# A decoder layer on eight cores: the first v chunk ahead of the second q and k, halved gate and output products, routed values written by ScalarE, eight exponential slots

## What was changed

- Units: the first v chunk and its two units come ahead of the second q and k chunks, in loading, splitting and use.
- Exponential slots: 8 for 4; the second four lie in v1, free once the second batch's last local values are done.
- hT, gate_logits and ffn come in two steps of 128 channels. The channels of h are stored quad by quad, so that the first half is complete after two quads, and the weights are permuted on the host to match.
- fv is no longer summed with its bias on VectorE and copied by GpSimd: ScalarE scales it by rstd straight into v_wide. Its bias is added per channel as h_t is copied, since the attention weights of a row sum to one.
- norm2 goes from VectorE to GpSimd, and the addition of EPS to the variance from GpSimd to VectorE.
- All five step lists are written anew. In the second batch VectorE has fq, squares, fk where it had fq, fk, squares.

```diff
-MP_SLOTS = 4
+MP_TILE, MP_SLOTS = 4, 8
...
-UNITS = [("q", 0, 0), ("k", 0, 0), ("q", 1, 0), ("k", 1, 0), ("v", 0, 0), ("v", 1, 0),
+UNITS = [("q", 0, 0), ("k", 0, 0), ("v", 0, 0), ("v", 1, 0), ("q", 1, 0), ("k", 1, 0),
          ("q", 2, 0), ("k", 2, 0), ("v", 0, 1), ("v", 1, 1), ("q", 3, 0), ("k", 3, 0)]
...
 ORDER = {
     "tensor": """
-        warm:0:8 warm:0:3 warm:0:1 warm:0:2 warm:0:5 warm:0:0 unit:0:0 warm:0:7 warm:0:6 warm:0:4 unit:0:1 unit:0:2
-        unit:0:3 unit:0:4 unit:0:5 unit:0:6 unit:0:7 scores:0:0 scores:0:1 unit:0:10 unit:0:8 unit:0:9 scores:0:2
+        warm:0:0 warm:0:6 warm:0:4 warm:0:2 warm:0:8 warm:0:5 warm:0:7 unit:0:0 warm:0:3 unit:0:1 unit:0:2 unit:0:3
+        unit:0:4 unit:0:5 unit:0:6 scores:0:0 scores:0:1 unit:0:7 unit:0:10 unit:0:8 warm:0:1 scores:0:2 scores:0:3
...
-        m_scores:1:5 m_again:1:1 m_scores:1:6 m_scores:1:7 m_turn:1:2 m_back:0:2 m_values:1:0 m_again:1:2 m_back:0:3
-        m_again:1:3 m_turn:1:3 m_again:1:4 m_back:1:0 hT:0:0 m_values:1:1 m_again:1:5 gate_logits:0:0 m_again:1:6
-        m_back:1:1 m_values:1:2 m_again:1:7 ffn:0:0 m_values:1:3 m_back:1:2 warm_again:0:21 m_back:1:3 hT:1:0 warm:0:9
-        warm:0:10 gate_logits:1:0 warm:0:11 warm_again:0:23 ffn:1:0 warm_again:0:19
+        m_scores:1:6 hT:0:0 m_turn:1:2 m_scores:1:7 m_again:1:2 m_values:1:0 m_back:0:2 m_turn:1:3 m_again:1:3
+        m_back:0:3 m_again:1:4 m_again:1:5 gate_logits:0:0 hT:0:1 m_back:1:0 m_values:1:1 gate_logits:0:1 m_again:1:6
+        m_again:1:7 m_back:1:1 ffn:0:0 ffn:0:1 m_values:1:2 m_values:1:3 m_back:1:2 m_back:1:3 warm_again:0:21 hT:1:0
+        hT:1:1 gate_logits:1:0 gate_logits:1:1 warm_again:0:23 ffn:1:0 warm:0:9 ffn:1:1 warm_again:0:19 warm:0:11
+        warm:0:10
...
     "vector": """
-        norm1:1:0 m_max:0:4 cross_norm:1:1 z2:1:0 z2:1:1 x2T:1:0 x2T:1:1 m_max:0:5 norm2:1:0 fq:1:0 fk:1:0 squares:1:0
-        newton:1:0 scaled:1:0 fkT:1:0 m_max:0:6 fqT:1:0 m_max:0:7 fv:1:0 m_back:0:0 m_max:1:0 m_max:1:1 m_max:1:2
+        cross_norm:1:1 norm1:1:0 m_max:0:4 z2:1:0 z2:1:1 x2T:1:0 x2T:1:1 m_max:0:5 fq:1:0 squares:1:0 fk:1:0 newton:1:0
+        scaled:1:0 fkT:1:0 m_max:0:6 fqT:1:0 m_max:0:7 m_back:0:0 m_max:1:0 m_max:1:1 m_max:1:2 m_back:0:1 m_max:1:3
...
+        def prob_slot(n):
+
+            s = n % MP_SLOTS
+            if s < MP_TILE:
+                return m_probs[:, s, :]
+            at = (s - MP_TILE) % 2 * BANK
+            return v1[:, (s - MP_TILE) // 2, at:at + BANK]
...
                 def inverse_std(n, b):
-                    pool.wait_ge(moments_done[n], b + 1)
-                    nc.gpsimd.tensor_scalar(var_eps[:, n, :], moments[:, n, :, 1], EPS, None, ALU.add)\
-                        .then_inc(var_done[n], 1)
                     pool.wait_ge(var_done[n], b + 1)
...
+                    elif name == "norm2":
...
+                        pool.wait_ge(moments_done[1], b + 1)
+                        pool.wait_ge(rstd_done[1], b + 1)
+                        for t in range(T):
+                            ins = nc.gpsimd.tensor_scalar(x2_kept[:, b % X2_SLOTS, t, :], z[:, 1, t, :], moments[:, 1, t, 0:1],
+                                                          rstd[:, 1, t:t + 1], ALU.subtract, ALU.mult)
+                        ins.then_inc(layer_done[1], 1)
...
-                    elif name == "v_copy":
-
-                        pool.wait_ge(v_wide_cleared, b + 1)
-                        pool.wait_ge(fv_done, b + 1)
-                        nc.gpsimd.tensor_copy(v_wide[b][:, :, :, 0:D3], by_head(fv)).then_inc(v_wide_done, 1)
...
                     elif name == "hT":
 
-                        pe.wait_ge(h_rows_done, (b + 1) * QUADS)
-                        transposed(step, h_rows)
...
+                        pe.wait_ge(h_rows_done, b * QUADS + (i + 1) * (QUADS // KC))
                         bank = ring.take(pe, *step)
                         for t in range(T):
...
+                            ins = nc.tensor.transpose(bank[:, t * P:(t + 1) * P], h_rows[:, t, i * P:(i + 1) * P], ident[:, :])
                         ins.then_inc(ring.filled(*step), 1)
...
+                    elif name in ("gate_logits", "ffn"):
...
+                        pe.wait_ge(h_t_done, b * KC + i + 1)
+                        if i == 0:
+                            ring.take(pe, name, b, 0)
+                        bank = ring.bank(name, b, 0)
+                        width, at = (NG, C) if name == "gate_logits" else (C, 0)
+                        for t in range(T):
+                            ins = nc.tensor.matmul(bank[:, t * width:(t + 1) * width], h_t[:, i, t * P:(t + 1) * P],
+                                                   wp_gate[:, i, at:at + width], start=(i == 0 and t == 0),
+                                                   stop=(i == KC - 1), skip_group_check=True)
+                        if i == KC - 1:
+                            ins.then_inc(ring.filled(name, b, 0), 1)
...
+                    elif name == "fv":
+
+                        act.wait_ge(rstd_done[1], b + 1)
+                        act.wait_ge(v_wide_cleared, b + 1)
+                        act.wait_ge(*ring.is_ready(*step))
+                        for t in range(T):
+                            ins = nc.scalar.activation(
+                                v_wide[b][:, t, :, 0:D3], both(ring.bank(*step))[:, t, :].rearrange("p (h d) -> p h d", d=D3),
+                                ACT.Identity, scale=rstd[:, 1, t:t + 1])
+                        ins.then_inc(v_wide_done, 1)
...
                             if n >= MP_SLOTS:
                                 before = divmod(n - MP_SLOTS, H3)
                                 act.wait_ge(*ring.is_ready("m_values", before[0], before[1] // 4))
-                            nc.scalar.activation(m_probs[:, n % MP_SLOTS, :], ring.bank("m_again", b, m)[:, :], ACT.Exp)\
+                            elif n >= MP_TILE:
+                                act.wait_ge(*ring.is_ready("values", B - 1, PAIRS - 1))
+                            nc.scalar.activation(prob_slot(n), ring.bank("m_again", b, m)[:, :], ACT.Exp)\
                                 .then_inc(m_exp_done, 1)
...
-                        copy(h_t[:, :, :], step, h_t_done)
+                        act.wait_ge(*ring.is_ready(*step))
+                        nc.scalar.activation(h_t[:, i, :], ring.bank(*step)[:, 0:N], ACT.Identity,
+                                             bias=column["fbv"][:, i:i + 1]).then_inc(h_t_done, 1)
...
+                        nc.vector.tensor_scalar(var_eps[:, 2, t:t + 1], moments[:, 2, t, 1:2], EPS, None, ALU.add)\
+                            .then_inc(var_done[2], 1)
```

More of the change, by code:

```diff
@@ L90 @@
[L90 to L99, removed]
@@ L105 @@
[L105 removed]
+        warm:0:0 warm:0:6 warm:0:4 warm:0:2 warm:0:8 warm:0:5 warm:0:7 unit:0:0 warm:0:3 unit:0:1 unit:0:2 unit:0:3
+        unit:0:4 unit:0:5 unit:0:6 scores:0:0 scores:0:1 unit:0:7 unit:0:10 unit:0:8 warm:0:1 scores:0:2 scores:0:3
+        turn:0:0 unit:0:9 unit:0:11 turn:0:1 scores:0:4 scores:0:5 unit:1:0 unit:1:1 turn:0:2 unit:1:4 values:0:0
+        values:0:1 scores:0:6 turn:0:3 unit:1:5 y:0:0 unit:1:6 y:0:1 values:0:2 values:0:3 scores:0:7 turn:0:4 unit:1:7
@@ new lines @@
+        unit:1:2 turn:0:5 y:0:2 unit:1:3 unit:1:10 y:0:3 values:0:4 values:0:5 turn:0:6 fold_bias:0:0 turn:0:7
+        scores:1:0 scores:1:1 scores:1:2 scores:1:3 values:0:6 values:0:7 y:0:4 y:0:5 turn:1:0 y:0:6 fold:0:0 unit:1:8
+        turn:1:1 y:0:7 brow:0:0 unit:1:9 x1T:0:0 x1T:0:1 unit:1:11 g:0:0 xv:0:0 cross_scores:0:0 values:1:0 values:1:1
+        cross_turn:0:0 cross_scores:0:1 cross_values:0:0 turn:1:2 cross_turn:0:1 scores:1:4 scores:1:5 scores:1:6
+        x2T:0:0 turn:1:3 cross_values:0:1 y:1:0 y:1:1 values:1:2 values:1:3 scores:1:7 x2T:0:1 turn:1:4 fq:0:0 fk:0:0
@@ L110 @@
[L110 to L114, removed]
@@ L120 @@
-        newton:1:0 scaled:1:0 fkT:1:0 m_max:0:6 fqT:1:0 m_max:0:7 fv:1:0 m_back:0:0 m_max:1:0 m_max:1:1 m_max:1:2
-        m_back:0:1 m_max:1:3 m_max:1:4 m_max:1:5 m_max:1:6 m_max:1:7 m_back:0:2 m_back:0:3 m_back:1:0 gate:0:0
-        m_back:1:1 factor:0:0 sum3:0:0 m_back:1:2 m_back:1:3 sum3:0:1 norm3:0:0 norm3:0:1 gate:1:0 factor:1:0 sum3:1:0
-        sum3:1:1 norm3:1:0 norm3:1:1
+        xT:0:0 split:0:0 split:0:1 unit:0:0 unit:0:1 split:0:2 split:0:3 split:0:4 split:0:5 split:0:6 split:0:7
+        unit:0:4 unit:0:5 unit:0:6 split:0:8 mask:0:0 unit:0:7 norm:0:0 mask:0:1 unit:0:10 norm:0:1 split:0:9 mask:0:2
@@ new lines @@
+        mask:0:3 norm:0:2 soft:0:0 unit:0:11 xT:1:0 mask:0:4 unit:1:0 norm:0:3 mask:0:5 unit:1:1 unit:1:4 split_out:0:0
+        values:0:0 values:0:1 mask:0:6 unit:1:5 soft:0:1 norm:0:4 unit:1:6 norm:0:5 values:0:2 values:0:3 mask:0:7
+        center:0:0 unit:1:7 norm:0:6 soft:0:2 norm:0:7 split_out:0:1 values:0:4 unit:1:10 values:0:5 fold_bias:0:0
+        mask:1:0 mask:1:1 norm:1:0 mask:1:2 values:0:6 norm:1:1 mask:1:3 values:0:7 fold:0:0 split:0:10 norm:1:2
```

(111 more changed lines are left out.)

61 lines of the change are left out of this document (27 added, 34 removed).

## What the kernel has to compute

```python
x = layernorm(x + local_attention(x, W_qkv, W_out))         # window 128, look back 1, RoPE, softmax
x = layernorm(x + softmax((x Wq + bq)(ctx Wk + bk)^T / 16) (ctx Wv + bv))
q, k, v = heads(x Wq.T + bq), heads(x Wk.T + bk), heads(x Wv.T + bv)      # 16 heads of 16
q = (q / norm(q) + query_embedding) * softplus(temperature)
h = softmax(q k^T / 4) v                                    # per head, then side by side: (N, 256)
gates = softmax(h @ Wr.T + br)                              # 15; the 3 highest are kept, times 3
sw = softmax(h @ Ws.T + bs)                                 # 2
factor = 2 * sw[0] * (sw[0] + sw[1]) + 2 * sw[1] * 3 * top3(gates)
x = layernorm(x + (h * factor) @ Wp.T + bp)
```

## Baseline

| | before |
|---|---|
| time, median of 3 | 179.76 us |
| profiled execution: its own time | 179.0 us |
| its span on the slowest core, and over all cores | 177.2 us, 173.9 to 177.2 us |
| TensorE matmul busy | 163.1 us (92%) |
| VectorE busy | 133.9 us (76%) |
| ScalarE busy | 103.7 us (58%) |
| GpSimd busy | 69.6 us (39%) |
| granted TensorE clock, mean of each core | 0.972 to 0.995 |

### Its profile

One profiled execution on the slowest core, in us unless ns is written; L12 is line 12 of the kernel. 1 busy time (PEld: TensorE's weight loads), 2 busy tenths in 40 slices (PEclk: granted clock), 3 DMA queues, 4 the chain that ended last, 5 costly groups with the idle time before them and its releaser, 6 DMA issues.

```text
span 177.2 us, 4013 instructions; the slowest of 8 cores (173.9 to 177.2 us)
## 1 busy us (share of the span) xinstructions
PE 163.1 (92%) x1280; PEld 128.1 (72%) x1280; DVE 133.9 (76%) x421; ACT 103.7 (58%) x301; POOL 69.6 (39%) x120
## 2 busy tenths in 40 slices
PE   7859999999999999999999999998999887999870
PEld 2549887899889787999878898885685543566540
DVE  0389999989589848577768896399889686926783
ACT  3333609996579268649678776343638563786200
POOL 3056555899916313347942566010152100000303
PEclk9996999999999699999999999999999999999996
DMA  4896447727984000330310005826051896000011
GB/s 139 183 344 224 122 117 244 209 83 156 275 273 108 0 0 6 86 93 0 79 43 0 6 0 97 201 39 143 5 122 13 157 184 129 2 5 0 17 48 59
DMA packets 12949, 17.77 MB, mean 100 GB/s; under 512 B 1088, under 2 KB 8064, under 8 KB 12928
## 3 DMA queue, kind: packets, MB, share of 16 engines
q1 hardware_dynamic: 12928, 17.51, 39.0%
HBM read 8.56 MB, written 0.52 MB: 51 GB/s over the span
## 4 chain that ended last, share of the span: by engine, by line
PE 74%; DMA 9%; DVE 7%; SPq 5%; ACT 2%; issue 2%; POOL 1%; POOLq 0%; DVEq 0%; ACTq 0%
PE bank L684 13%; PE bank L640 7%; PE bank L694 7%; PE y_bank L745 7%; PE bank L717 6%; PE bank L729 5%; DMA h_rows<-in_w_qkv 4%; PE bank L706 4%; PE bank L704 3%; PE bank L900 3%; SPq L443 3%; DMA fk_parts<-wqkv_low 2%; PE bank L834 2%; PE bank L886 2%; PE bank L731 2%; DMA wqkv_high<-m_row 2%
## 5 line engine op out<-in xcount | busy, mean ns | idle before, releaser
L564 POOL TENSOR_SCALAR probs<-probs,row_inv 128x128 f32<-128x128 f32 x64 | 27.4, 448 | 20.4 <-DVE row_inv L1290 20.2
L993 ACT ACTIVATE probs<-scores,neg_max 128x128 f32<-128x128 f32 x64 | 28.5, 452 | 6.7 <-DVE neg_max L1281 4.9
L556 POOL TENSOR_TENSOR qk_rot<-qk_rot,rope_sin 128x512 f32<-128x512 f32 x16 | 23.9, 1503 | 11.4 <-DVE rope_sin L1269 11.3
L1281 DVE CUSTOM_DVE_ANT_0 scores<-bank,mask_s 128x128 f32<-128x128 f32 x64 | 19.4, 352 | 4.8 <-ACT probs L993 4.2
L1299 DVE TENSOR_REDUCE m_max<-bank 128x2 f32<-128x512 f32 x32 | 20.1, 681 | 3.3 <-PE bank L868 3.3
L1119 ACT ACTIVATE m_probs<-bank 128x512 f32<-128x512 f32 x32 | 17.0, 603 | 3.5 <-PE bank L886 2.1
L684 PE MATMUL bank<-x_t_high,wqkv_high 128*128 128x256 f32 x64 | 14.6, 311 | 2.3 <-DVE wqkv_low L1208 1.8
L1005 ACT ACTIVATE probs_t<-bank 128x384 f32<-128x384 f32 x32 | 13.8, 485 | 1.7 <-PE bank L717 1.6
L655 PE MATMUL y_bank<-warm_tile 128*128 128x512 bf16 x44 | 13.9, 448 | 1.0 <-POOL warm_tile L533 1.0
L684 PEld LDWEIGHTS bank<-x_t_high,wqkv_high 128*128 128x128 f32 x64 | 10.7, 203 | 4.5 <-DVE wqkv_low L1208 3.4
L717 PE MATMUL bank<-ident,probs 128*128 128x128 f32 x96 | 13.5, 276 | 0.0
(11 more groups left out here) (232 smaller groups left out, 409.3 us busy)
## 6 DMA issues: line engine op xcount, KB each, us to landing
qk_t<-qk_rot SPq DMA_DIRECT2D x16, 256.0 KB, 3.7
wqkv_high<-wqkv_low SPq DMA_DIRECT2D x8, 256.0 KB, 4.6
v<-in_w_qkv SPq DMA_DIRECT2D x2, 512.0 KB, 9.1
m_probs<-in_w_out SPq DMA_DIRECT2D x1, 1024.0 KB, 8.7
fk_parts<-wqkv_low SPq DMA_DIRECT2D x4, 256.0 KB, 4.2
fq_parts<-wqkv_low SPq DMA_DIRECT2D x4, 256.0 KB, 3.7
cross_ws<-in_cross_w SPq DMA_DIRECT2D x1, 768.0 KB, 9.6
x_kept<-in_routed_w SPq DMA_DIRECT2D x1, 768.0 KB, 8.8
```

The costliest lines, as they stand in the source:

```text
L556: nc.gpsimd.tensor_tensor(tile, tile, both(rope_sin[n % 2]), ALU.add).then_inc(rot_done, 1)
L564: ins = nc.gpsimd.tensor_scalar(tile, tile, row_inv[:, n % STAT_SLOTS, t:t + 1], 1.0, ALU.mult, ALU.mult)
L993: ins = nc.scalar.activation(probs[:, n % P_SLOTS, lo:hi], scores[:, n % S_SLOTS, lo:hi], ACT.Exp, bias=neg_max[:, at, t:t + 1], scale=-1. ...
L1281: ins = nc.vector.tensor_tensor_reduce(out=scores[:, n % S_SLOTS, lo:hi], in0=ring.bank("scores", b, h)[:, lo:hi], in1=mask_s[:, (1 - t) * ...
```

## A guess before measuring

TensorE, busy almost without a gap, bounds until about 116 us, then the second batch's dependent chain. +0.8 - 1.0 - 1.2 - 1.0 - 0.1 = -2.5 us gives 177.3; predicted 177.4 us, range 175.4 to 179.4.

## Measured

Change in run time: -0.65%.

| | before | with the change |
|---|---|---|
| time, median | 179.83 us (4 runs, 179.73 to 180.09) | 178.76 us (4 runs, 178.6 to 181.0) |
| ratio, with its 95% interval | | 0.9935 (0.9916 to 0.9955) |
| profiled execution: its own time | 179.0 us | 178.6 us |
| its span on the slowest core; over all cores | 177.2 us; 173.9 to 177.2 | 176.8 us; 171.3 to 176.8 |

The change is faster by 0.65%, 1.2 us by the ratio. Forecast were 2.4 us, to 177.4.

A forecast was written before the change was run, and what follows sets the result against it.

The forecast's parts named there:

- The front: Start of the kernel: TensorE's third unit waits longer for the 512-column third chunk, less one narrow chunk; +0.8 us.
- fk out of the chain, with the variances: Second batch's chain: fk sum leaves it, and two variances no longer cross to GpSimd ahead of it; -1.0 us.
- Eight slots: At the end: exponential quads overlap instead of waiting for the quad before, limited by DMA rows and maxima; -1.2 us.
- Halving: Behind the last quad: half of transposes, h_t and gates remains; gate products about 0.5, transposes and copy 0.5; -1.0 us.
- The last variance on VectorE: At the end: the last variance, 0.30 us on GpSimd, moves to VectorE; -0.1 us.

## Afterwards

### Why the gain was forecast twice too large

The main cause of the measured 1.2 us: the work behind g, the second batch's last large product before its dependent chain, got 2.1 us shorter on the mean core (1.5 to 2.8, and 1.9 on the slowest), and what was changed ahead of g, the wide v chunk at the front and the lists behind it, gave about 0.9 us of that back on the slowest core. With only the steps behind g changed the kernel took 0.9875 of the old time (0.9806 to 0.9943), and with only those ahead of it 1.0102 (1.0053 to 1.0151). The whole took 0.9935.

- **The front, forecast +0.8 us: the sign was right.** The prediction said that the third unit would wait longer for a chunk twice as wide. The first six units end 1.5 us later on the mean core (20.68 us against 19.16), and 0.4 of that is TensorE's clock, at its lower level in more stretches there (last section). The prediction started from a wait of 1.84 us that only the profiled slowest core had; with the change every core waits 2.51 us or more, and on the slowest 1.28 of the 1.99 us are the later landing of the load. What the prediction did not see is the middle: TensorE's idle time between 22 and 60 us fell from 0.85 to 0.05 us, and on the mean core g ends where it did (116.12 against 115.97 us). Core 7, the slowest of both profiles, had 0.04 us of that idle time before and so nothing to get back: its six units end 1.65 us later and its g 1.55. By subtraction all that changed ahead of g cost 0.9 us (2.1 less 1.2, and 0.7 with the slowest core's own 1.9); with the old work behind g it cost 1.8, between 0.9 and 2.7. Why the two differ is not settled, and their intervals allow that they don't. No run changed the chunk's width or place alone, so its share of this is read from the waits, not measured.
- **fk out of the chain, with the variances -1.0 us: the step that failed most.** The prediction took the 0.87 us from the start of fk to that of the sum of squares as a saving. Both lists have fk ahead of the Newton steps, so it only traded places: VectorE stood 0.98 us for the squares instead, where before it had done fk, and from the start of fq to the first Newton step it takes 3.25 us for 3.28 on every core. What did get shorter is the product of fq with its scale, 0.69 us for 1.12, because a GpSimd copy no longer runs beside it, and the stretch from g to the fq sum, by 0.35 us, where the prediction has the two variances and where norm2 also left VectorE's list; part of both is lost again behind them. From g to the second batch's first second scores the change saved 0.4 us. With nothing but fk put ahead of the squares again, the stretch from the fq sum to the first scores grew by 0.57 us; that holds for the new list of TensorE, which brings the fk product later than the old one did.
- **Eight slots, -1.2 us: right in the main.** From the second batch's first second scores to its last value product it took 13.58 us for 14.63, on every core, so 1.05. The reason given holds as well, except that before only two of the four quads, not all, stood for a value product right ahead of their exponentials (0.49 and 0.85 us on core 7); with the change none does. With four slots and the new order nearly kept, exponentials stood three times 1.25 to 1.78 us for a value product, and the kernel took 1.0185 of the old time; 1.6 us of that loss lie earlier, ahead of the second batch's first scores. So slots and lists together gave the 1.05, and the slots alone were not priced.
- **Halving, -1.0 us: right in the main, 0.79 measured.** Of the gate products half hid, as forecast: behind the last copy of h_t they take 0.67 us and took 1.11 (core 7), so 0.44 of the forecast 0.5. The other 0.5, for transposes and copy, came to 0.36: the transposes of the first half began before the last h rows were done, but its copy began 0.10 us behind them, since TensorE's list has the first transposes behind the last m_back, although their rows are complete two quads earlier.
- **The last variance on VectorE, -0.1 us: +0.13 us measured** from the gate sum to the end. The step itself gave what was forecast: on core 7 the last variance's stretch, from the start of the last moments to that of the last normalisation, went from 1.27 to 1.18 us. But the same addition for the first half of the rows, 0.15 us, now stands in VectorE's list between the two halves' last sums, which start 1.31 us apart and were 1.10 apart; the prediction left that out.

Behind g the forecast was -3.3 us and the traces show -2.1: 0.6 of the gap is fk and the variances, 0.4 the halving and the last variance together, 0.15 the slots. That the front came out near the forecast +0.8 is luck: it is what is left of a loss of 1.5 us and a gain in the middle that was not in the sum.

### What to carry to other kernels

A step taken out of a chain is saved only if it lands behind the chain's next consumer on its engine: read the new list to the point where the wait ends, and look who fills or leaves the gap. Where a fixed order was laid out as a whole, a part of it can't be priced by putting it alone into the old one: cut both at one step, and swap the halves. And with a metric that is the slowest core, look at a wait on every core before forecasting from it: here the 1.84 us stood on one core of eight, and idle time farther on, which pays for a later start, was missing on that very core.

### What the runs showed of the hardware

- VectorE's subtraction of the wide chunk took 1.95 us on core 7 of the changed kernel, and the two GpSimd rotations beside it 2.68; in the kernel before the same subtraction took 1.21 us, and the two rotations that began behind it 4.00. The product of fq with its scale took 1.12 us on VectorE, and GpSimd's copy beside it 0.61, in the kernel before; with fk put first it was 0.69 and 1.05; with the change they ran apart, at 0.69 and 0.61 (all on core 2). The Trainium skill, SBUF — State Buffer, "Who interferes with whom", says that a VectorE instruction with two inputs in SBUF contends with a GpSimd instruction that reads it; these traces agree, the cost falling once on one and once on the other.
- TensorE's granted clock fell to its lower level, 1.2 GHz, in single stretches that cost 1.7 us each (two of them 3.4 us). Between 8 and 22 us of the changed kernel, where TensorE had stood 2.5 to 4.1 us for the chunk, core 7 shows one and core 5 two (mean clock 0.88 and 0.76), while cores 0, 4 and 6, which had stood 2.5, 2.9 and 2.5 us, show none, and cores 1, 2 and 3, which had stood 2.5, show one each:

```profile
8.00:22.00 14.00, 9.59 (x56) 8.01 (x55) 10.04 (x13) 7.06 (x11) 3.96 (x4) 0.88 0.68 206
```

```profile
8.00:22.00 14.00, 9.90 (x47) 8.05 (x46) 9.46 (x12) 6.53 (x10) 3.79 (x4) 0.76 0.72 215
```

  These are busy us and counts by engine for core 7 and core 5, then the granted clock. The spread of the cores' spans, 173.9 to 177.2 us before and 171.3 to 176.8 with the change, goes with such stretches: core 0 of the changed kernel, with the shortest span, had none ahead of g. Summed over the eight cores, seven such 1.7 us were lost ahead of g before (1.5 us on the mean core) and ten with the change (2.1). Core 7, the slowest, lost two in both profiles, so its later g is not of the clock. With one profile each it stays open whether the change brings more of them.
